# Four source columns fetched row by row on SyncE, messages in PSUM, weights ahead of the bulk loads

**Trace summary.** The page is one execution under the profiler, slowest core; times in us unless marked ns, Lnnn a source line. Parts: engine busy times, 40 slices in busy tenths (PEclk is TensorE's granted clock), DMA queues, the critical chain, the costliest instruction groups (busy, mean ns, idle before and its releaser), DMA issues. The chain is left out here.

```text
span 1273.3 us, 6023 instructions
## 1 busy us (share of the span) xinstructions
PE 334.8 (26%) x1873; PEld 266.3 (21%) x1873; DVE 490.1 (38%) x740; ACT 183.4 (14%) x278; POOL 595.9 (47%) x596
## 2 busy tenths in 40 slices
PE   0021000101000211036655455565641211112023
PEld 0021000101000100035544344453430101011013
DVE  4130000300101100058867787877752066245440
ACT  0110000100000000012223333133320012111110
POOL 6777777777777777400000000000057707767703
PEclk9985555555555655567877778786775555555555
DMA  7800000200001200013202222100100000000000
GB/s 174 173 13 13 14 13 13 76 12 12 12 12 40 48 12 12 7 37 94 65 1 65 65 65 65 33 17 32 33 22 8 8 0 11 11 10 11 12 2 6
DMA packets 26421, 42.21 MB, mean 33 GB/s; under 512 B 13366, under 2 KB 22883, under 8 KB 23133
## 3 DMA queue, kind: packets, MB, share of 16 engines
q1 hardware_dynamic: 5080, 32.23, 9.0%
q0 software_dynamic: 18880, 9.07, 4.5%
q10 hardware_dynamic: 2430, 0.54, 0.2%
HBM read 26.39 MB, written 16.04 MB: 33 GB/s over the span
## 5 line engine op out<-in xcount | busy, mean ns | idle before, releaser
L561 POOL DMA_INDIRECT out_dram<-ends,scat_idx x196 | 193.1, 985 | 507.2 <-DMA out_dram<-xm 407.7
L497 POOL DMA_INDIRECT ends<-in_x_dram,dst_idx x196 | 200.6, 1023 | 62.5 <-issue 62.5
L497 POOL DMA_INDIRECT ends<-in_x_dram,src_idx x196 | 199.5, 1018 | 62.0 <-issue 59.7
L1020 DVE TENSOR_TENSOR xm<-ps_om,xm 125x512 f32<-125x512 f32 x50 | 32.8, 684 | 323.0 <-issue 171.8
L717 PE MATMUL ps_tm<-ident,xcm 125*128 125x125 f32 x200 | 36.9, 316 | 286.3 <-issue 218.7
L717 PEld LDWEIGHTS ps_tm<-ident,xcm 125*128 125x128 f32 x200 | 26.8, 163 | 291.5 <-issue 220.2
L730 PE MATMUL ps_om<-w_blocks,htm 128*125 128x128 f32 x400 | 82.8, 336 | 0.0
L751 PE MATMUL ps_te<-ident,xce 128*128 128x128 f32 x98 | 27.5, 434 | 197.7 <-DVE xce L1053 166.9
L729 PE MATMUL ps_om<-bias_parts,ones 128*125 128x128 bf16 x200 | 48.1, 241 | 83.7 <-issue 82.5
L730 PEld LDWEIGHTS ps_om<-w_blocks,htm 128*125 128x125 f32 x400 | 70.1, 220 | 0.0
L613 ACT ACTIVATE htm<-ps_tm 128x500 f32<-128x500 f32 x50 | 29.4, 588 | 272.4 <-remote 165.0
(11 more groups left out here) (194 smaller groups left out, 822.8 us busy)
## 6 DMA issues: line engine op xcount, KB each, us to landing
xm<-in_x_dram SPq DMA_DIRECT2D x12, 896.0 KB
out_dram<-xm SPq DMA_DIRECT2D x12, 896.0 KB
er<-in_edge_attr_2x_dram SPq DMA_DIRECT2D x1, 3696.0 KB
ends<-in_x_dram,src_idx POOLq DMA_INDIRECT x196
ends<-in_x_dram,dst_idx POOLq DMA_INDIRECT x196
out_dram<-ends,scat_idx POOLq DMA_INDIRECT x196
er<-in_edge_attr_2x_dram SPq DMA_DIRECT2D x1, 2048.0 KB
xm<-in_x_dram SPq DMA_DIRECT2D x12, 104.0 KB
```

The lines of the kernel that those rows point to most:

```text
L497: nc.gpsimd.indirect_dma_start(ends[:, side, j, :], None, x, bass.IndirectOffsetOnAxis(ap=idx[:, j:j + 1], axis=0)).then_inc(done, 16)
L561: nc.gpsimd.indirect_dma_start(out, bass.IndirectOffsetOnAxis(ap=idx, axis=0), of, None, bounds_check=N - 1, oob_is_err=False).then_inc(s_ ...
L1020: V.tensor_tensor(o, ps_om[u % 2][0:PN, :], o, ALU.add).then_inc(s_done, 1)
```

**Starting point.**

| what | value |
|---|---|
| median of 3 runs | 1268.47 us (1267.86 to 1268.48) |
| profiled execution: its own time | 1275.38 us |
| its span | 1273.3 us |
| VectorE (DVE) busy | 490.1 us, 38% |
| GpSimd (POOL) busy | 595.9 us, 47% |
| TensorE (PE) busy | 334.8 us, 26% |
| ScalarE (ACT) busy | 183.4 us, 14% |
| mean granted TensorE clock | 0.623 |

**Task.**

```python
h  = relu(layernorm(x))                                  # every node
en = (h @ W2s + b2s).reshape(n, 2, 32)[src]              # per edge, the source's row
ev = (h @ W2d + b2d).reshape(n, 2, 32)[dst]              # per edge, the destination's row
e  = sum(leaky_relu(en + ev, 0.2) * attn, axis=-1)       # score
ee = exp(e - segment_max(e, dst)[dst])
alpha = ee / max(segment_sum(ee, dst)[dst], 1e-9)
msg = softmax(en * edge_attr * alpha, axis=-1)
g_sum = segment_sum(msg, dst).sum(heads)
out = x + (h + g_sum) @ W1 + b1
```

**Patch.** The SINGLE = 4 last columns' source rows are no longer gathered by GpSimd. SyncE reads their indices from `src_idx` into registers, four at a time for one partition, and issues one DMA of 128 bytes for each: 512 DMAs, in 13 batches of 9 or 10 partitions, each batch behind the store and the next load of a node chunk. The last edge group waits for all of them. SyncE's first load of x waits for the weights; ScalarE issues the weights before block 1's source indices; SyncE loads block 0's edge attributes ahead of node chunks 1 and 2. EARLY (columns gathered before the flag is looked at) goes from 2 to 4. The messages of block 1 go to a PSUM bank, by two products and a sum in place of one product and a sum; those of block 0 share the space of `closed`. Two small uses of `ps_om` near the end go to `ps_s` and `ps_en`.

```diff
-    EARLY = 2
+    EARLY = 4
+    SINGLE = 4
+    SINGLE0 = C - SINGLE
...
+        msg_of = (closed_of[0], ps_om[0][0:EP, 0:F * N3[1]].rearrange("p (f c) -> p f c", c=N3[1]))
...
         def gathered(g):
...
-            return 16 * 2 * (n - early)
+            single = SINGLE if g == NG - 1 else 0
+            return 16 * (2 * (n - early) - single)
...
-            move(0, True)
-            load_indices(sp, 1, dst_idx, dst, s_dst)
-            for m in range(1, XB):
-                move(m, True)
-            for k in (0, 1):
-                (edge attributes of block k)
+            sp.wait_ge(s_w, WEIGHT_DMAS)
+            move(0, True)
+            load_indices(sp, 1, dst_idx, dst, s_dst)
+            load_attr(0)
+            for m in range(1, XB):
+                move(m, True)
+            load_attr(1)
             for m in range(M):
                 u, n = CHUNKS[m]
                 sp.wait_ge(s_done, u + n)
                 move(m, False)
                 if m + XB < M:
                     sp.wait_ge(s_store[m % XB], 32 * (m // XB + 1))
                     move(m + XB, True)
+                if m == 0:
+                    sp.wait_ge(s_sorted, 1)
+                    sp.wait_ge(s_src[1], 16 * IDX_DMAS[1])
+                for p in range(EP * m // M, EP * (m + 1) // M):
+                    _, edges = nc.values_load_multi_w_load_instructions(
+                        src_idx[p:p + 1, SINGLE0:C], engines=[mybir.EngineType.SP], min_val=0, max_val=N - 1,
+                        skip_runtime_bounds_check_because="src has nodes of x")
+                    for j, v in enumerate(edges):
+                        sp.dma_start(ends[p:p + 1, 0, SINGLE0 + j, :], x[ds(v, 1), :]).then_inc(s_single, 16)
...
             def gather(j, done):
                 for side, idx in ((0, src_idx), (1, dst_idx)):
+                    if side == 0 and j >= SINGLE0:
+                        continue
...
             load_indices(act, 0, src_idx, src, s_src)
-            load_indices(act, 1, src_idx, src, s_src)
             (weights, biases, attn)
+            load_indices(act, 1, src_idx, src, s_src)
...
                 dve.wait_ge(s_gather[g], gathered(g))
+                if g == NG - 1:
+                    dve.wait_ge(s_single, 16 * EP * SINGLE)
...
-                V.tensor_tensor(e3, e3, over(rsum[:, 0:H * n]), ALU.mult).then_inc(s_zn, 1)
-                V.tensor_tensor(msg.rearrange("p f c -> p c f"), e4[:, :, 0, :], e4[:, :, 1, :],
-                                ALU.add).then_inc(s_msg, 1)
+                rs = rsum[:, 0:H * n].rearrange("p (c h a) -> p c h a", h=H, a=1).to_broadcast([EP, n, H, F])
+                if k:
+                    by_column = msg.rearrange("p f c -> p c f")
+                    V.tensor_tensor(by_column, e4[:, :, 0, :], rs[:, :, 0, :], ALU.mult).then_inc(s_zn, 1)
+                    V.tensor_tensor(e4[:, :, 1, :], e4[:, :, 1, :], rs[:, :, 1, :], ALU.mult).then_inc(s_zn, 1)
+                    dve.wait_ge(s_zn, T0[1] + H * (u + 1))
+                    V.tensor_tensor(by_column, by_column, e4[:, :, 1, :], ALU.add).then_inc(s_msg, 1)
+                else:
+                    V.tensor_tensor(e4, e4, rs, ALU.mult).then_inc(s_zn, 1)
+                    dve.wait_ge(s_zn, t + 1)
+                    V.tensor_tensor(msg.rearrange("p f c -> p c f"), e4[:, :, 0, :], e4[:, :, 1, :],
+                                    ALU.add).then_inc(s_msg, 1)
...
-            nc.tensor.transpose(ps_om[1][0:EP, 0:H], right_max[0:H, 0:EP], ident[0:H, 0:H]).then_inc(s_kappa, 1)
+            nc.tensor.transpose(ps_s[0:EP, 0:H], right_max[0:H, 0:EP], ident[0:H, 0:H]).then_inc(s_kappa, 1)
...
-                    mm = nc.tensor.matmul(ps_om[0][0:F, 0:1], er[:, c, h * F:(h + 1) * F], fwd[:, h, c:c + 1],
+                    mm = nc.tensor.matmul(ps_en[0:F, 0:1], er[:, c, h * F:(h + 1) * F], fwd[:, h, c:c + 1],
```

More of the change, by code:

```diff
@@ L240, in reuse @@
                 return v
-            return reuse(n * H, F), reuse(F, n), [reuse(F, n), reuse(F, n)], reuse(F, n), [reuse(n, F), reuse(n, F)]
-        z, msg_of, run_of, closed_of, run_t = zip(*(last_part(k) for k in (0, 1)))
+            return reuse(n * H, F), [reuse(F, n), reuse(F, n)], reuse(F, n), [reuse(n, F), reuse(n, F)]
+        z, run_of, closed_of, run_t = zip(*(last_part(k) for k in (0, 1)))
         def f_by_c(v, n):
@@ L300, in gnn_kernel @@
         s_early = sem("s_early")
+        s_sorted = sem("s_sorted")
+        s_single = sem("s_single")
         s_again = sem("s_again")
@@ L465, in move, with load_attr @@
                         sp.dma_start(out_n[p0:p1, there, :], here).then_inc(s_store[m % XB], 16)
-            move(0, True)
-            load_indices(sp, 1, dst_idx, dst, s_dst)
-            for m in range(1, XB):
-                move(m, True)
-            for k in (0, 1):
+            def load_attr(k):
                 for p0, p1, n in rows_full(k):
@@ L476, in _ @@
                                  ).then_inc(s_attr[k], 16)
-            if PADS:
-                sp.dma_start(er[EP - 1:EP, C - PADS:C, :], r_e[0:PADS, :].rearrange("(p c) j -> p c j", p=1)
-                             ).then_inc(s_attr[1], 16)
+                if k == 1 and PADS:
+                    sp.dma_start(er[EP - 1:EP, C - PADS:C, :], r_e[0:PADS, :].rearrange("(p c) j -> p c j", p=1)
+                                 ).then_inc(s_attr[1], 16)
+            sp.wait_ge(s_w, WEIGHT_DMAS)
[5 more added lines that the diff above has]
+            load_attr(1)
             for m in range(M):
@@ L935, in _ @@
             dve.wait_ge(s_border, 16)
-            step(V.tensor_copy(border_f[:], border[:]))
+            V.tensor_copy(border_f[:], border[:]).then_inc(s_sorted, 1)
+            dve.wait_ge(s_sorted, 1)
             step(V.tensor_copy(dst_f[:], dst_ext[:]))
@@ L1179, in third @@
                 dve.wait_ge(s_zr, t + 1)
-                V.tensor_tensor(e3, e3, over(rsum[:, 0:H * n]), ALU.mult).then_inc(s_zn, 1)
-                dve.wait_ge(s_zn, t + 1)
-                V.tensor_tensor(msg.rearrange("p f c -> p c f"), e4[:, :, 0, :], e4[:, :, 1, :],
-                                ALU.add).then_inc(s_msg, 1)
+                rs = rsum[:, 0:H * n].rearrange("p (c h a) -> p c h a", h=H, a=1).to_broadcast([EP, n, H, F])
[10 more added lines that the diff above has]
+                                    ALU.add).then_inc(s_msg, 1)
                 dve.wait_ge(s_msg, t + 1)
@@ L1273, in _ @@
             dve.wait_ge(s_kappa, 1)
-            step(V.tensor_copy(kappa[:], ps_om[1][0:EP, 0:H]))
+            step(V.tensor_copy(kappa[:], ps_s[0:EP, 0:H]))
             ab = alpha_border.rearrange("p (h c) -> p h c", h=H)
@@ L1286, in _ @@
             dve.wait_ge(s_bsum, 1)
-            step(V.tensor_copy(left_sum[:, 0:1], ps_om[0][0:F, 0:1]))
+            step(V.tensor_copy(left_sum[:, 0:1], ps_en[0:F, 0:1]))
             fix(1)
```

**After the run.** The kernel now needs 0.97% more time.

The changed kernel takes 1280.20 us (median of 6 runs, 1279.07 to 1281.79) against 1268.23 us (6 runs) before: ratio 1.0097, 95% interval 1.0084 to 1.0110, so 12 us slower. The profiled execution took 1280.87 us, its span is 1279.2 us; the profiled execution of the kernel before lay 7 us above its own median, so the two spans (1273.3 and 1279.2 us) differ by only 5.9 us.

The account below looks back on a forecast made before the run. Two regimes bound the kernel: GpSimd's gathers, with other engines hardly advancing, then VectorE's pace of about 37 us a chunk, scatters following. Gains 5.4 + 9 + 3, about 17 us, gave 1251 us, range 1225 to 1300.

Parts of the forecast that it names:

- the slow regime: While GpSimd gathers, other engines hardly advance: VectorE waits 44.12 us before a 0.69 us addition although TensorE's product was ready.
- A batch of row fetches costs 27 to 32 us: SyncE behind each node chunk: 40 row DMAs 17 us, ten register reads 1 to 1.5 us each; fits into 37 us.
- The last edge group needs its rows only some 50 us after the last chunk: End of the node chunks: some 50 us remain before the last batch's rows are needed, besides three buffers as slack.
- The strongest way to a slower kernel: After the gathers: batches take 50 us or more, SyncE sets the pace, about 1340 us; chance of slower 0.25.
- Four gathers fewer give 5.4 us: GpSimd's gathers: one side's 196 take 1.34 us each, so four fewer give 5.4 us.
- the weights first give 40 us of lead, worth 9 us: Start of VectorE's work: weights land near 10 us, first node chunk some 40 us earlier, worth about 9 us later.
- the two terms that were priced at 12: Weights issued first, 9 us, and block 1's messages in PSUM, 3 us.
- PSUM messages give 3 us: Message steps: messages in PSUM replace a strided sum of 0.83 us; 0.3 us less in each of eleven steps.

**Why the prediction was wrong.**

The changed kernel, in which SyncE fetches 512 rows of x in 13 batches in place of four of GpSimd's gathers, takes 1280.2 us against 1268.2 us; 1251 us and a faster kernel were forecast. The main cause of the outcome: SyncE's 13th and last batch of row fetches is issued behind the last node chunk's store, and the completion of that store is also what releases GpSimd's scatters. Beside the scatters the 40 row DMAs took 95.41 us instead of 22.33 us, and the other engines' work was held up beside them; the last edge group, which needs the rows, started only at 1018.42 us, and block 1's softmax and all that follows came later with it. With these 40 DMAs moved into the twelve earlier batches and nothing else changed, the kernel took 1264.6 us, 0.9948 of the kernel before (95% interval 0.9925 to 0.9971), where the changed kernel stands at 1.0097. With the scatters held back until the rows had landed it took 1263.3 us (0.9926). So the cause is shown twice: by moving the batch, and by moving the scatters.

Step by step:

- *While GpSimd gathers, the other engines hardly advance (the slow regime).* Seen rightly, and used only for the gathers. The scatters make a like regime: in the kernel before, VectorE waited 34.32 us in front of one instruction of 0.69 us and went on at 1020.90 us, 4 us after block 0's last scatter. The prediction named the scatters only as what follows, and gave the regime no part in the end of the kernel.
- *A batch of row fetches costs 27 to 32 us.* Right for the quiet stretch, if a little high (22.33 us, 0.56 us a row). It was priced in the quiet stretch alone, though SyncE is subject to the slow regime as the others are: 157.50 us for 36 rows beside the gathers, 95.41 us for 40 beside the scatters.
- *"The last edge group needs its rows only some 50 us after the last chunk", so the batch fits.* This is the step that failed. The time was there (in the kernel before that group starts 47.9 us after the first scatter, at 981.88 us), but the batch needed 95 us. It cost 16.3 us between the first scatter and the end (355.6 against 339.3 us). The delay of the last group itself is larger, 40.3 us (1018.42 us, and 978.11 us with the rows in twelve batches): 29.2 us because the work ahead of it was held up beside batch and scatters together, 11.01 us of waiting for the rows. Much of that was hidden, since without the batch VectorE stands still for 30.11 us behind the group's first instructions; what is left is that the whole group, 16.0 us from its first instruction to block 1's softmax, now comes after block 0's scatters, where otherwise only its second half does (5.7 us from the end of that standstill).
- *The strongest way to a slower kernel: SyncE sets the pace from the end of the gathers on, about 1340 us.* It did not happen. In the stretch without gathers and scatters, SyncE was idle for 9 to 15 us between a batch and the next store at seven of the ten batches; at the other three it was 0.05 to 3.1 us, since the chunks followed each other there in 28 to 30 us and not in 37, and a batch of 27 to 32 us would not have fitted. With the rows in twelve batches the kernel is faster than before. The slower kernel came through the one batch that the estimate treated like the others.
- *Four gathers fewer give 5.4 us; the weights first give 40 us of lead, worth 9 us.* The gathers ended 5.5 us earlier in the profiles (519.72 against 525.21 us for the start of the last). The 9 us were not there. With everything but the row fetches in place (weights first, new load order, PSUM messages) the kernel took 1267.17 us, 0.9983 of the kernel before (0.9959 to 1.0007): about 2 us, at most 5, for the two terms that were priced at 12. The 40 us of lead were read off one profiled execution, 7 us above its kernel's median, in which VectorE waited 40.07 us for the weights; with the row fetches alone, and the weights loaded as before, it waited 16.30 us at that place and started the first chunk at 41.00 us, against 42.70 us in the changed kernel. In the changed kernel SyncE also starts to load x only once the weights are there, at 21.89 us. Where 14.4 us were forecast for gathers and weights, about 4 us are left at the first scatter, by the estimate from the medians (12.0 us slower in all, 16.3 us lost behind the first scatter).
- *PSUM messages give 3 us.* Per step, two products and a sum of 0.56, 0.55 and 0.56 us replace one product and one sum of 0.95 and 0.83 us, which saves 0.1 us of work and not 0.3. None of it is seen at the end: first scatter to end is 339.5 us with them (rows in twelve batches) and 339.3 us in the kernel before, and with the messages back in SBUF the changed kernel took 1280.98 us.

With the last batch kept clear of the scatters the kernel is at 1264.6 us: there is a gain, but only about two fifths of what was forecast (6.6 us of 17, by the ratio 0.9948). So the forecast of 1251 us would have failed by its gains too, the 9 us for the weights above all.

The Trainium skill says on its page "DMA: Bandwidth & Descriptors", section "SWDGE vs HWDGE vs iDMA", that DMAs issued by SyncE are immune to VectorE's interference with GpSimd's descriptor generation. No run here tests that. What these runs measure is SyncE's work beside GpSimd's own issuing, and there it is not immune: 95.41 against 22.43 us for the same 40 DMAs, with and without scatters beside them.

**What to carry to other kernels.**

When work is moved from GpSimd to another queue, price it once in the quiet stretch and once beside GpSimd's indirect DMAs, and look at where its last piece falls: here 40 of 512 DMAs decided the sign. If a phase of indirect DMAs slows every other engine, what is needed soon should be issued ahead of it; holding the scatters back by 25 us cost nothing in the end (1263.3 us, against 1264.6 us with the batch moved away, which is no clear difference), because the others used the quiet time and GpSimd no longer had to wait between the blocks. A wait that is to be removed should be looked for in more than one profiled execution before it is priced: here the 40.07 us at the weights were 16.30 us in that of a kernel that loads them in the same order. And a saving on VectorE inside a stretch that is full of waits for others should be counted as nothing until a wait is shown to shrink.

**What the runs showed of the hardware that was not expected.**

- While GpSimd issues indirect DMAs (one every 1.3 to 1.4 us), single register instructions of SyncE's sequencer took up to 1397 ns, against 29 to 42 ns without them. So it is not only transfers that are slow: instructions that move no data through a DMA are held up too. What the engines share there was not found.
- VectorE's chain of work with TensorE and ScalarE is held up more when SyncE issues beside the scatters: it came to the end of block 0's messages 54.2 us after the first scatter without SyncE's batch (978.00 us), and 83.6 us after it with the batch (1007.22 us).
- A row fetched with a register address costs 0.56 us of SyncE in the quiet stretch, register read, address arithmetic and issue included (22.33 us for 40), and 2.4 us beside the scatters, 4.4 us beside the gathers (157.50 us for 36).
